# Unread TensorE products ahead of the first expert, a last token group scattered in two parts, and table values read singly

### What does this kernel compute?

```python
h = embed(x)                                  # patches @ W + b, class tokens, positions
h = h + attention(layernorm(h))               # 16 heads of 64, causal
r = layernorm(h)
p = softmax(r @ W_router)                     # 8 experts
w, idx = top_k(p, 2);  w = w / (sum(w) + 1e-8)
y_e = (silu(r @ W_gate[e] + b_gate[e]) * (r @ W_up[e] + b_up[e])) @ W_out[e] + b_out[e]
out = h + sum over the two chosen e of w_e * y_e      # 32 x 38 x 256
```

### What does the change do?

1. In the last group's attention turn, the first two blocks are chosen (`mark`), ranked (`rank_early`) and placed (`place_last`) as soon as their logits are there; the third block follows after the turn. The choice is taken from the logits, not from the softmax, and the weights (`weigh_last`) are computed after the table. GpSimd scatters in the order block 0, block 1 for the first choice, block 0 for the second, block 2 for the first, then blocks 1 and 2 for the second.
2. SyncE reads one table value before the first expert's tile and the other seven behind it. ScalarE and VectorE read all eight before their first step on that tile, not after.
3. TensorE runs products of `ones` with a weight of the first expert into bank 6, which nobody reads: 6 before it waits for the table, and 3 after each of its eight table reads, all ahead of the first tile's transposes.

```diff
+            if not following:
+                for new, old in ((("mark", 0), ("route", 1)), (("rank", 1), ("proj", 2)), (("place", 1), ("ln2", 2))):
+                    steps.insert(steps.index(old) + 1, new)
...
+        def bound(eng, e):
+
+            if e == EXPERTS:
+                return eng.value_load(tab[0:1, 1, EXPERTS - 1:EXPERTS], min_val=EXPERTS, max_val=MAXTILES)
+            return eng.value_load(tab[0:1, 0, e:e + 1], min_val=e, max_val=MAXTILES - 1)
+
         def all_bounds(eng):
-
-            firsts = [eng.value_load(tab[0:1, 0, e:e + 1], min_val=e, max_val=MAXTILES - 1) for e in range(1, EXPERTS)]
-            return [0] + firsts + [eng.value_load(tab[0:1, 1, EXPERTS - 1:EXPERTS], min_val=EXPERTS, max_val=MAXTILES)]
+            return [0] + [bound(eng, e) for e in range(1, EXPERTS + 1)]
 
...
             sp.wait_ge(s_tab, 1)
-            at = all_bounds(sp)
+            at = [0, bound(sp, 1)]
...
+                if e == 0:
+                    at += [bound(sp, n) for n in range(2, EXPERTS + 1)]
...
-            scatter(GROUPS)
+
+            for k, s, placed in ((0, 0, 1), (0, 1, 1), (1, 0, 2), (0, 2, 3), (1, 1, 2), (1, 2, 4)):
+                pool.wait_ge(s_placed, placed)
+                pool.indirect_dma_start(
+                    out=Xs, out_offset=bass.IndirectOffsetOnAxis(ap=pos_i[0:NS[s], k, s:s + 1], axis=0),
+                    in_=xn2[0:NS[s], s, :], in_offset=None).then_inc(s_scat[k], 16)
...
+            at = all_bounds(act)
             rows_hi(0)
             act.wait_ge(s_bcols, 1)
-            at = all_bounds(act)
...
+            def rank_early(dst):
+
+                pe.wait_ge(s_marked, 1)
+                pe.wait_ge(s_carry, GROUPS + 1)
+                n = 2 * EXPERTS
+                pe.matmul(dst[0:BM, 0:n], lower[0:BM, 0:BM], flat(A)[0:BM, 0:n], start=True, stop=False)
+                pe.matmul(dst[0:BM, 0:n].rearrange("p (s e) -> p s e", e=EXPERTS), ones[0:BM, 0:BM],
+                          carry[0:BM].rearrange("p (a e) -> p a e", a=1).broadcast_to([BM, 2, EXPERTS]),
+                          start=False, stop=False)
+                return pe.matmul(dst[0:BM, EXPERTS:n], ones[0:BM, 0:BM], A[0:BM, 0, :], start=False, stop=True)
+
+            def rank_late(dst):
+
+                pe.wait_ge(s_marked, 2)
+                pe.matmul(dst[0:BM, 0:EXPERTS], lower[0:BM, 0:BM], A[0:BM, 2, :], start=True, stop=False)
+                pe.matmul(dst[0:BM, 0:EXPERTS], ones[0:BM, 0:BM], carry[0:BM, :], start=False, stop=False)
+                pe.matmul(dst[0:BM, 0:EXPERTS], ones[0:BM, 0:BM], A[0:BM, 0, :], start=False, stop=False)
+                return pe.matmul(dst[0:BM, 0:EXPERTS], ones[0:BM, 0:BM], A[0:BM, 1, :], start=False, stop=True)
...
-                        rank(g, T.bank_of(use)).then_inc(s_mm, 1)
+                        (rank_early(T.bank_of(use)) if i else rank(g, T.bank_of(use))).then_inc(s_mm, 1)
...
-            rank(GROUPS, bank[0]).then_inc(s_mm, 1)
+            rank_late(bank[0]).then_inc(s_mm, 1)
...
+            def unread(n):
+
+                for _ in range(n):
+                    pe.matmul(bank[6][:], ones[:], Wgh[0][:, 0, :], start=True, stop=True)
+
+            pe.wait_ge(s_wlo, 1)
+            unread(6)
             pe.wait_ge(s_tab, 1)
-            at = all_bounds(pe)
+            at = [0]
+            for e in range(1, EXPERTS + 1):
+                at.append(bound(pe, e))
+                unread(3)
...
+            def mark(a, b, before):
+
+                n, done = b - a, [before]
+
+                def step(ins, wait=True):
+                    done[0] += 1
+                    ins.then_inc(s_mark, 1)
+                    if wait:
+                        dve.wait_ge(s_mark, done[0])
+
+                for s in range(a, b):
+                    step(dve.max(top[:, s, :], LG[:, s, :]), s == b - 1)
+                for s in range(a, b):
+                    step(dve.max_index(tix[:, s, :], top[:, s, :], LG[:, s, :]), s == b - 1)
+                step(dve.tensor_copy(tif[:, a:b, :], tix[:, a:b, 0:2]))
+                step(dve.tensor_tensor(lohi[:, 0, a:b], tif[:, a:b, 0], tif[:, a:b, 1], ALU.min), False)
+                step(dve.tensor_tensor(lohi[:, 1, a:b], tif[:, a:b, 0], tif[:, a:b, 1], ALU.max))
+                for k in range(2):
+                    step(dve.tensor_tensor(hot[:, GROUPS, k, a:b, :], be(iota[:], n), bc3(lohi[:, k, a:b], n),
+                                           ALU.is_equal), k == 1)
+                dve.tensor_tensor(A[:, a:b, :], hot[:, GROUPS, 0, a:b, :], hot[:, GROUPS, 1, a:b, :], ALU.add
+                                  ).then_inc(s_marked, 1)
+
+            def place_last(a, b, src, before):
+
+                n, done = b - a, [before]
+
+                def step(ins):
+                    done[0] += 1
+                    ins.then_inc(s_place, 1)
+                    dve.wait_ge(s_place, done[0])
+
+                step(dve.tensor_tensor(rk[0:BM, a:b, :], src, be(region[:], n)[0:BM], ALU.add))
+                for k in range(2):
+                    step(dve.tensor_tensor(tmp8[0:BM, a:b, :], hot[0:BM, GROUPS, k, a:b, :], rk[0:BM, a:b, :], ALU.mult))
+                    step(dve.tensor_reduce(posf[0:BM, GROUPS, k, a:b], tmp8[0:BM, a:b, :], AX.X, ALU.add))
+                    dve.tensor_copy(pos_i[0:BM, k, a:b], posf[0:BM, GROUPS, k, a:b]).then_inc(s_placed, 1)
+
+            def weigh_last():
+
+                done = [0]
+
+                def step(ins, wait=True):
+                    done[0] += 1
+                    ins.then_inc(s_wgt, 1)
+                    if wait:
+                        dve.wait_ge(s_wgt, done[0])
+
+                dve.wait_ge(s_rexp, GROUPS + 1)
+                step(dve.tensor_reduce(sm[:], ex[:], AX.X, ALU.add))
+                step(dve.reciprocal(ri[:], sm[:]))
+                step(dve.tensor_tensor(pr[:], ex[:], bc3(ri[:]), ALU.mult))
+                for s in range(NSUB):
+                    step(dve.max(tpr[:, s, :], pr[:, s, :]), s == NSUB - 1)
+                step(dve.tensor_tensor(sm[:], tpr[:, :, 0], tpr[:, :, 1], ALU.add))
+                step(dve.tensor_scalar(sm[:], sm[:], 1e-8, None, ALU.add))
+                step(dve.reciprocal(ri[:], sm[:]))
+                step(dve.tensor_tensor(pw[:], pr[:], bc3(ri[:]), ALU.mult))
+                for k in range(2):
+                    step(dve.tensor_tensor(tmp8[:], hot[:, GROUPS, k], pw[:], ALU.mult))
+                    step(dve.tensor_reduce(wst[:, GROUPS, k, :], tmp8[:], AX.X, ALU.add))
+
...
-                    if kind == "place":
+                    if kind == "mark":
+                        mark(0, 2, 0)
+                    if kind == "place" and i == 1:
+                        mm_full(dve, T, g, ("rank", 1))
+                        dve.wait_ge(s_sent, GROUPS + 1)
+                        place_last(0, 2, T.bank_of(("rank", 1))[0:BM, 0:2 * EXPERTS].rearrange("p (s e) -> p s e", s=2),
+                                   0)
+                        dve.sem_inc(s_mmdve, 1)
+                    if kind == "place" and i == 0:
...
-            for part in range(4):
-                choose(GROUPS, part)
+            mark(2, 3, 9)
+            dve.tensor_tensor(sh[:], LG[:], bc3(top[:, :, 0]), ALU.subtract).then_inc(s_sh, 1)
             dve.wait_ge(s_mm, END["mm"] + 1)
-            place(GROUPS, bank[0][0:BM, 0:NSUB * EXPERTS].rearrange("p (s e) -> p s e", s=NSUB), final=True)
-
-
-            done = [GROUPS * PLACE + 5]
...
-            choose(GROUPS, 4)
-            choose(GROUPS, 5)
+            weigh_last()
...
+            dve.wait_ge(s_tab, 1)
+            at = all_bounds(dve)
             rows_lo(0)
             dve.wait_ge(s_bo, 16)
             dve.wait_ge(s_bcols, 1)
             dve.sem_inc(s_hid, 2)
             dve.sem_inc(s_hTlo, 2)
             dve.sem_inc(s_ysb, 1)
-            at = all_bounds(dve)
```

More of the change, by code:

```diff
@@ L263, in vit_tower @@
         s_A = sem("s_A")
+        s_mark = sem("s_mark")
+        s_marked = sem("s_marked")
+        s_place = sem("s_place")
+        s_placed = sem("s_placed")
+        s_wgt = sem("s_wgt")
         s_pos_i = sem("s_pos_i")
@@ L1324, in choose, with place @@
                                                tmp8[:], AX.X, ALU.add))
-            def place(turn, src, final=False):
+            def place(turn, src):
                 done = [turn * PLACE]
@@ L1342, in place @@
                     dve.tensor_copy(pos_i[0:BM, k, :], pf).then_inc(s_pos_i, 1)
-                if final:
-                    return
                 for s in range(NSUB):
@@ L1485, in _ @@
             turn(LAST, GROUPS - 1)
-            for part in range(4):
-                choose(GROUPS, part)
+            mark(2, 3, 9)
+            dve.tensor_tensor(sh[:], LG[:], bc3(top[:, :, 0]), ALU.subtract).then_inc(s_sh, 1)
             dve.wait_ge(s_mm, END["mm"] + 1)
-            place(GROUPS, bank[0][0:BM, 0:NSUB * EXPERTS].rearrange("p (s e) -> p s e", s=NSUB), final=True)
```

(3 more changed lines are left out.)

### What does the profiler show before the change?

How to read it: one execution, slowest core, us unless ns; L and a number is a source line. 1 busy time by engine, 2 the same in 40 slices (tenths; PEclk the granted TensorE clock), 3 DMA queues, 4 the chain that set the end, 5 groups by cost and what they waited for, 6 DMA issues and landing times.

```text
span 493.9 us, 10061 instructions
## 1 busy us (share of the span) xinstructions
PE 424.2 (86%) x3147; PEld 389.0 (79%) x3147; DVE 249.7 (51%) x805; ACT 213.8 (43%) x556; POOL 156.0 (32%) x149
## 2 busy tenths in 40 slices
PE   2779999999999999999999998721999999999920
PEld 1768889998889988889988887721999999999910
DVE  3761565631675631665622657461355545555553
ACT  2365753435662436663335557210344344445300
POOL 4132050200051200051200055526156316655474
PEclk9989999999999999999999997965799999999965
DMA  7999930000210000010700010024627754422245
GB/s 184 364 369 369 320 122 9 3 1 0 71 50 1 0 0 0 0 51 0 255 1 0 1 53 4 1 94 114 248 67 225 255 171 169 149 99 66 75 133 159
DMA packets 37482, 52.53 MB, mean 106 GB/s; under 512 B 4246, under 2 KB 30623, under 8 KB 37308
## 3 DMA queue, kind: packets, MB, share of 16 engines
q1 hardware_dynamic: 26392, 32.38, 19.6%
q0 software_dynamic: 6448, 15.19, 9.7%
q10 hardware_dynamic: 4612, 4.59, 2.9%
HBM read 30.37 MB, written 21.75 MB: 106 GB/s over the span
## 4 chain that ended last, share of the span: by engine, by line
PE 65%; issue 13%; DVE 7%; ACT 4%; DMA 4%; POOL 3%; SPq 2%; ACTq 1%; POOLq 0%; DVEq 0%
PE bank L949 15%; PE bank L951 13%; PE bank L950 13%; PE bank L1035 8%; PE bank L1059 5%; PE bank L1046 3%; PE bank L1030 2%; DMA X<-in_x_dram 2%; POOL raws L775 2%; PE bank L1164 1%; PE bank L1071 1%; PE bank L958 1%; ACT Wph L898 1%; DVE xn L1471 1%; SPq L513 1%
## 5 line engine op out<-in xcount | busy, mean ns | idle before, releaser
L697 POOL DMA_INDIRECT Xs<-xn,pos_i x30 | 33.8, 1127 | 125.9 <-DVE pos_i L1342 118.3
L1428 DVE TENSOR_REDUCE rowmax<-bank 114x4 f32<-114x456 f32 (+1 forms) x48 | 27.6, 576 | 57.2 <-PE bank L1035 55.3
L859 ACT ACTIVATE PP<-bank,nmax 114x114 f32<-114x114 f32 (+1 forms) x192 | 50.4, 356 | 7.7 <-DVE nmax L1432 7.7
L1035 PEld LDWEIGHTS bank<-KT,QT 64*114 64x114 f32 (+1 forms) x384 | 37.8, 165 | 10.7 <-issue 10.7
L1035 PE MATMUL bank<-KT,QT 64*114 64x114 f32 (+1 forms) x384 | 45.8, 259 | 0.0
L1059 PE MATMUL bank<-V,PP 114*114 114x65 f32 (+1 forms) x384 | 41.7, 253 | 0.0
L1059 PEld LDWEIGHTS bank<-V,PP 114*114 114x114 f32 (+1 forms) x384 | 39.4, 173 | 0.0
L714 POOL TENSOR_TENSOR Wgl<-raws,Wgh 128x1024 fp32r<-128x1024 f32 x8 | 19.2, 2399 | 59.0 <-ACT Wgh L898 54.5
L1533 DVE SCALAR_TENSOR_TENSOR bank<-bank,bcols,gact 128x384 f32<-128x384 f32 x36 | 22.5, 625 | 29.7 <-ACT gact L913 16.1
L848 ACT ACTIVATE V<-bank 114x512 f32<-114x512 f32 (+1 forms) x24 | 14.3, 597 | 47.5 <-PE bank L951 47.5
L869 ACT ACTIVATE PP<-bank 114x456 f32<-114x456 f32 (+1 forms) x48 | 24.4, 509 | 19.3 <-PE bank L1046 19.2
(11 more groups left out here) (200 smaller groups left out, 1249.6 us busy)
## 6 DMA issues: line engine op xcount, KB each, us to landing
Xs<-zero SPq DMA_DIRECT2D x1, 12288.0 KB, 40.2
X<-in_x_dram SPq DMA_DIRECT2D x24, 144.0 KB
xs<-Xs SPq DMA_DIRECT2D x9, 384.0 KB, 3.7
Xs<-ysb ACTq DMA_DIRECT2D x9, 384.0 KB, 4.4
raws<-in_L_ffn_W_gate_dram POOLq DMA_DIRECT2D x6, 512.0 KB, 5.4
raws<-in_L_ffn_W_up_dram POOLq DMA_DIRECT2D x6, 512.0 KB, 6.4
raws<-in_L_ffn_W_out_dram POOLq DMA_DIRECT2D x6, 512.0 KB, 7.8
H<-out_dram SPq DMA_DIRECT2D x1, 1152.0 KB, 5.8
```

The costliest lines, as they stand in the source:

```text
L697: pool.indirect_dma_start(out=Xs, out_offset=bass.IndirectOffsetOnAxis(ap=pos_i[0:NS[s], k, s:s + 1], axis=0), in_=xn2[0:NS[s], s, :], in_ ...
L859: ins = act.activation(Pr[0:n, r, h * n:(h + 1) * n], T.bank_of(("S", i))[0:n, h * n:(h + 1) * n], ACT.Exp, bias=nmax[0:n, r, h:h + 1], sc ...
L1035: ins = pe.matmul(dst[0:n, h * n:(h + 1) * n], QT[r, half * 4 + h, t], KT[r, half * 4 + h, t], start=False, stop=(h == 3))
L1428: dve.tensor_reduce(rowmax[0:n, r, :], T.bank_of(use)[0:n, 0:4 * n].rearrange("p (h k) -> p h k", h=4), AX.X, ALU.max).then_inc(s_rm, 1)
```

### How fast was the old version?

| what | value |
|---|---|
| median of 3 runs | 497.6 us (494.93 to 497.65) |
| profiled execution | 495.77 us, span 493.9 us |
| TensorE matmuls busy | 424.2 us (86% of the span) |
| VectorE, ScalarE, GpSimd busy | 249.7, 213.8, 156.0 us |
| last group: first maximum of the choice starts (L1294) | 324.92 us |
| matrix of choices `A` starts, takes (L1313) | 328.03 us, 0.18 us |
| first and last scatter of the last group start (L697) | 330.46 us, 337.61 us |
| one scatter instruction, mean (L697) | 1127 ns |
| last step of the table starts, takes (L1510) | 332.16 us, 0.17 us |
| TensorE idle before the first tile's transposes (L1164) | 11.85 us |

### What happened to the run time?

Faster: a run takes 1.1% less time than it did.

The kernel after takes 490.65 us (median of 4 runs, 489.28 to 492.1) against 496.41 us (4 runs, 494.93 to 497.65): a ratio of 0.9886, 95% interval 0.9837 to 0.9934. That is 5.8 us less. The profiled executions are 489.28 and 495.77 us, their spans 487.5 and 493.9 us.

The account below looks back on a forecast made before the run. The prediction took TensorE's wait for the first expert's rows, behind ranks, table, reads and transfer, as the bound. Transposes 4.5 us earlier plus 0.5 and 2.6 us from the warm clock sum to 7.6 us: 490.0 us, range 486.0 to 494.0.

Parts of the forecast that it names:

- a 7.6 us gain: Whole kernel: transposes 4.5 us earlier, 0.5 us less to the first gate product, 2.6 us saved on 18 slow matmuls.
- The shorter chain to the table: Choice of experts: marking the last block from its logits saves about 1.9 us, table ready near 330.5 and not 332.3.
- The rows 6.6 us earlier: First expert's rows, for which TensorE waits: they would land near 335.7, 6.6 us earlier.
- the two savings behind the 6.6: Ahead of the rows' transfer: about 1.9 us from the shorter chain; one read (0.7 us) replacing eight (6.1 us).
- Four scatters must be out: Before the rows' transfer: four of six scatters must be out; the fourth, issued near 328.3, should not hold.
- The transfer's time: First rows' transfer: old trace begins it at 338.47, TensorE resumes at 342.28; forecast has the rows landing near 335.7.
- The products in TensorE's queue: Ahead of the first transposes: 30 unread products, 0.43 us each at half and 0.23 at full clock, end near 337.8.
- 4.5 us left of the rows' gain: First tile's transposes: with the unread products ahead of them, they start 4.5 us earlier and not 6.6.
- The feared loss: TensorE's table reads each wait for three products to drain; 8 rounds take 11 to 15 us, about 497 us; no separate chance.
- The warm clock: First expert's tile on TensorE: 0.5 us less from transposes to first gate product, 2.6 us saved on 18 slow matmuls.

### Why was the prediction right, and where it was not?

The forecast of 490.0 us (486 to 494) was met by 490.65 us, and the way was largely as forecast: the rows came earlier, the clock was up for the first tile, and the rest of the kernel kept the gain. That the number fell so close is in part luck. The old kernel stood at 497.6 us when the forecast of a 7.6 us gain was made, and at 496.41 us in the comparison; the medians differ by 5.8 us. Most of the terms were somewhat too large: in the traces the first tile's store moved by 6.6 us where the sum was 7.6.

**Main cause: the first expert's rows arrive earlier.** The table is ready sooner, SyncE reads one value of it and not eight ahead of the rows' transfer, and the scatters that the transfer needs go out sooner (the last of them starts 4.0 us after the last logits and not 8.6). With the unread products taken out and everything else of the change kept, the kernel takes 491.93 us, 0.9891 of before (0.9858 to 0.9923); the whole change is at 0.9886 (0.9837 to 0.9934). TensorE's transposes of the first tile there start 5.4 us sooner after the last logits (12.2 against 17.6 us). The products, put into the old kernel alone, give 0.9977 (0.9949 to 1.0004), which is no measurable gain.

**The shorter chain to the table.** Forecast 1.9 us; measured 2.0 (from the last logits to the table 5.6 against 7.6 us). Right.

**The rows 6.6 us earlier.** Measured 5.4 us at the transposes without the products; in the whole change, where the products hold them, the rows landed 5.2 us sooner. As printed, the two savings behind the 6.6 (1.9 us, and 0.7 in place of 6.1 us for the reads) would come to 7.3 us; the 6.1 us run up to the transfer's issue and so hold some 0.6 us after the last read, which one read has as well.

**Four scatters must be out, and that "should not hold" the transfer.** This step failed. The transfer waits until the scatter has landed, not until it is out: in the chain of waits of the kernel without products it is issued 4.05 us after the fourth scatter began (332.02 to 336.07), and 3.70 us of that is the scatter. SyncE, its table read done, waited 1.0 us for it (0.8 us in the whole change). The Trainium skill, in "DMA: Bandwidth & Descriptors", section "Anatomy of one DMA — SWDGE (gpsimd) path", says that a transfer issued by GpSimd has a fixed cost of about 2.0 us and signals only when its last byte is confirmed. The trace agrees in kind, with more time: the scatter instruction took 1.1 us, and SyncE went on 2.6 us after it.

**The transfer's time.** The 3.8 us of the old trace was taken over. Issued while the last scatters were under way it took 4.1 us without the products and 4.5 us in the whole change; with the eight reads put back ahead of it, it was issued after them and took 3.1 us. That the scatters slow it fits these traces but is not tested by itself. With the scatter's wait this is why the rows came 5.2 to 5.4 us earlier and not 6.6.

**The reads and the scatters hide each other.** In the old kernel the single read alone brought the transposes 1.0 us forward. With the eight reads put back into the whole change they came 2.8 us forward (that kernel also had the products, but idled 0.9 us for the rows): the transfer was issued 2.1 us earlier and took 0.65 us less. The single read and the new choice together, without products, gave 5.4 us. The forecast priced the table and the reads one after the other and did not say that neither brings its price alone.

**The products in TensorE's queue.** That they hold the transposes was foreseen, with 4.5 us left of the rows' gain; 3.7 us were left, as they ended at 338.9 and not near 337.8: they began 0.3 us later than forecast, and a pause of 0.8 us at the table came on top. With 22 products and not 30 the transposes started 1.9 us earlier in the trace; its median, 491.58 us, can't be told from 490.65. The feared loss, each table read on TensorE waiting until the products ahead had drained, did not come: after that one pause, 24 products ran on in 7.3 us.

**The warm clock.** Forecast 0.5 us up to the first gate product and 2.6 us in the tile; measured 0.6 and 2.35 us against the old trace, 0.5 and 2.0 us against the kernel without products. The mechanism was right and the sizes near. As the worth of the products they are gross: the products also make the transposes start 1.7 us later than without them, so the first tile is stored only 0.76 us earlier, and the medians don't resolve that. The forecast's own terms give the products a net of 1.0 us (0.5 and 2.6 less the 2.1 us of hold).

**What can't be settled.** The 0.76 us between the products' gain in one trace and the equal medians lies within the scatter of the runs. No run has the new choice and scatter order without both the single read and the products, and none moves the table reads on ScalarE and VectorE alone; from the transposes to the first gate product the kernel without products took 2.90 us, and the old kernel with only the single read, where those reads stay behind, 2.91 us, so no worth of that move shows there.

### What carries over to other kernels?

When a chain of small steps feeds a transfer, list all that the transfer waits for and when each one ends, landing included; removing one of two waits that end close together buys only the distance between them (here 1.4 us at the issue and 1.0 us at the transposes, of 5.4). Work that only keeps TensorE's clock up must end when the data comes: too much of it delays the real work (here the rows lay ready for 1.5 us), and if it ends early the clock may fall again before it is used.

### What did the runs show of the hardware?

A full clock outlasted a pause, and then did not. With the products alone in the old kernel TensorE ran them to 343.0, idled 2.6 us, did 0.85 us of transposes at granted clock 1.00, idled 1.6 us, and in that second pause, near 347.8, the clock fell to 0.50 (1.2 GHz) and stayed there for about 3 us of dense matmuls. In the kernel after, a pause of 1.5 us behind 10 us of products and 0.8 us of transposes left it at 1.00 (2.4 GHz).

How long the slow stretch lasts was not the same either: 5.8 us from the first gate product in the old kernel, 4.9 us without the products, 3.7 us with the single read alone, behind 11.85, 8.4 and 10.8 us of idle TensorE. The Trainium skill, in "TensorE: Matmul & The Clock Gate", section "Part 1: The HAM clock gate", says that the slow clock is the default, that activity releases it, and that the number of slow matmuls differs from run to run of the same kernel. The traces agree on the first two: 0.50 from 324 to 342 us, through the whole old wait, and a rise under the products. On the third they have one trace of each kernel; but the mean granted clock of the 21 runs of the old kernel beside the experiments goes from 0.939 (498.2 to 499.6 us) to 0.950 (494.0 and 494.6 us). So a difference of 1 us between single traces of such a stretch may be chance.
